# Row maxima split into two fp16 parts in four copies, subtracted in 32-row matmul tiles

## The chip, the cores and the metric

The program runs on one NeuronCore of a Trainium2 chip. The metric is the device time of one execution in microseconds (us). Three timed executions of the kernel before stand at 318.47, 320.69 and 321.5 us. A change of about 1% (3.2 us) is what a measurement of this kernel can tell from no change.

## What is computed

The input is 16 sequences of 256 tokens by 128 channels. Each goes through a layer norm, a linear attention with random features, a second layer norm with a residual, a feed-forward part with a spike count, and a last layer norm with a residual. What the change touches are the features of the queries and keys:

```python
def favor_features(data, proj):
    dn = data / math.sqrt(hd)
    norm_sq = 0.5 * jnp.sum(dn * dn, axis=-1, keepdims=True)
    comb = jnp.einsum('bhnd,md->bhnm', dn, proj) - norm_sq
    comb = comb - jnp.max(comb, axis=-1, keepdims=True)
    return jnp.exp(comb) / math.sqrt(m) + EPS
q_p = favor_features(q, projection_matrix)
k_p = favor_features(k, projection_matrix)
kv = jnp.einsum('bhnm,bhnv->bhmv', k_p, v)
out = jnp.einsum('bhnm,bhmv->bhnv', q_p, kv)
```

There are 16 heads of 8 channels and 64 features for each head. So a sequence has 256 x 16 maxima for the queries and as many for the keys, and each is subtracted from 64 numbers ahead of the exponential.

## The kernel before

Every engine has its own instruction stream, written out by hand, and all order between engines is by semaphores. A software pipeline of six stages runs over the 16 sequences: in one slot of the program each engine does stage 0 of one sequence, stage 1 of the one before it, and so on (`s.active(k)` asks if stage k has a sequence in this slot). The first six slots are written out, the middle ones are a loop of two slots, and the last ones are written out again. In the middle a slot is the same piece of work each time.

The names: `stack` holds the projected queries and keys as fp16 high and low parts, `pst` the projection matrix. `wide[0..2]` are three PSUM tensors of 128 x 1024 fp32 (two banks each), `m0` and `m1` are one bank each.

What happens to the maxima in a slot:

1. `features` (L605 to L612, TensorE, four 128 x 256 matmuls) makes the scores with tokens on the partitions. VectorE takes the maxima of 16 heads by a reduction (`maxima`, L815) into `nmax_q` and `nmax_k`, negated.
2. GpSimd splits each fp32 maximum into three bf16 parts (`split`, L401 to L415): copy, subtract, copy, subtract. They stand in 48 of the 128 columns of `parts_q` or `parts_k`; the other columns are zero. It does so once in a slot for the queries (both 128-token tiles at once) and once for each of the two key tiles.
3. TensorE transposes the parts (L740 for the queries, L629 for the keys), ScalarE copies them to SBUF (`parts_qt` L519, `parts_kt` L558).
4. TensorE subtracts: a matmul of the parts with `ind`, a matrix of zeros and ones, adds the negated maxima to the scores that lie in PSUM. For the keys that is `sub_max_k` (L631), two matmuls of 512 columns for a tile; for the queries `features_t` (L614), where the scores are made anew in transposed form (L621), each of four followed by its subtraction (L623), 256 columns each. `features_t` runs twice in a slot, for half 0 and half 1.
5. ScalarE takes the exponential into `eq_t` (L565) and `ek` (L573).

Other lines that matter: the transpose of the attention's output L751, its copy `att_t` by ScalarE (L527), its projection L762, the bias add `a_sb` by VectorE (L863); the statistics of VectorE (L807, L812) with GpSimd's part of the norms (L389 to L399, L433); the masking `kvt` by VectorE (L902) and its transpose L691; the matmuls in column tiles of 32, L678 and L708 (`tile_position=(0, c * PW)`), which run four at a time on 32 columns of the array each; the feed-forward's matmuls L725 and L771. The wait that stands ahead of half 0 on TensorE reads:

```python
                    pe.wait_ge(s_ptq_sb, b3 + 1)
                    wait(pe, s_relu, b5 + 1)
                    wait(pe, s_maxq, 2 * (b3 + 1))
                    features_t(s, 3, 0)
```

Of the kernel before, what the change touches and what calls it, by code (L numbers as in the profile page):

```python
# [18 lines left out]
F16 = mybir.dt.float16  # L19
BF16 = mybir.dt.bfloat16  # L20
ALU = mybir.AluOpType
ACT = mybir.ActivationFunctionType
AX_X = mybir.AxisListType.X

P = 128
# [4 lines left out]

SPLIT_SCALE = 64.0


# [22 lines left out]
def sandwich_kernel(nc, x, qkv_w, qkv_b, proj_w, proj_b, pm, w_fc, w_proj, const, indicator, out):  # L56
    NB, N, D = x.shape
    M, HD = pm.shape
    H = D // HD
# [20 lines left out]
    with ExitStack() as ctx:  # L80
        def sb(name, shape, dt=F32):
            return ctx.enter_context(nc.sbuf_tensor(name, shape, dt))
# [8 lines left out]
        kv_mask = cst[:, P + HG + 2:]  # L91
        ident_bf = sb("ident_bf", [P, P], BF16)
        ind = sb("ind", [P, HM], F16)
# [34 lines left out]
        parts_qt = sb("parts_qt", [P, N], BF16)  # L128
        parts_kt = sb("parts_kt", [P, N], BF16)
        ek = sb("ek", [P, NT, NP, MW])  # L130
# [163 lines left out]
        N_CONST = 8  # L294
        ZEROED = 10

# [70 lines left out]
        def _(pool):  # L367

            pool.memset(parts_q[:, :, :], 0.0).then_inc(s_zero, 1)
            pool.memset(parts_k[:, :, :], 0.0).then_inc(s_zero, 1)  # L370
            for i in range(2):
                pool.memset(vaug[i][:, :, :, :], 0.0).then_inc(s_zero, 1)
            pool.memset(ek[:, :, :, 2 * M:MW], EPS8).then_inc(s_zero, 1)
            pool.memset(neg_half[:, :], -0.5).then_inc(s_zero, 1)
            pool.wait_ge(s_zero, 6)
            for i in range(2):
# [25 lines left out]
            def split(nm, rem, parts, lo_t, hi_t, s_split, first):  # L402

                n = nm[:, lo_t:hi_t, :]
                r = rem[:, lo_t:hi_t, :]
                a = [parts[:, lo_t:hi_t, H * i:H * (i + 1)] for i in range(3)]
                settle(pool)
                pool.tensor_copy(a[0], n).then_inc(s_split, 1)
                pool.wait_ge(s_split, first + 1)
                pool.tensor_tensor(r, n, a[0], ALU.subtract).then_inc(s_split, 1)  # L410
                pool.wait_ge(s_split, first + 2)
                settle(pool)
                pool.tensor_copy(a[1], r).then_inc(s_split, 1)
                pool.wait_ge(s_split, first + 3)
                pool.tensor_tensor(a[2], r, a[1], ALU.subtract).then_inc(s_split, 1)  # L415

            def body(s):
# [26 lines left out]
                if s.active(2):  # L444
                    pool.wait_ge(s_maxq, 2 * b2 + 2)
                    wait(pool, s_ptq, b2)
                    split(nmax_q, rem_q, parts_q, 0, NT, s_spq, 4 * b2)

            def split_k(b, t):
                pool.wait_ge(s_maxk, 2 * b + t + 1)  # L450
                if t == 0:
                    wait(pool, s_ptk, 2 * b)
                split(nmax_k, rem_k, parts_k, t, t + 1, s_spk, 8 * b + 4 * t)

# [4 lines left out]
        def _(act):  # L459
# [6 lines left out]
            act.activation(wv_t[:, :], wide[0][:, 2 * P:3 * P], ACT.Copy).then_inc(s_wcopy, 1)  # L466
            act.activation(ident_bf[:, :], ident, ACT.Copy).then_inc(s_wcopy, 1)

# [10 lines left out]
            def body(s):  # L479
# [36 lines left out]
                if s.active(3):  # L516
                    act.wait_ge(s_ptq, b3 + 1)
                    wait(act, s_qt, 2 * b3)
                    act.activation(parts_qt[:, :], m0[:, 0:N // 2].bitcast(BF16), ACT.Copy).then_inc(s_ptq_sb, 1)  # L519
                if s.active(5):  # L520
# [34 lines left out]
            def copy_parts_k(m, b, t):  # L555
                act.wait_ge(s_ptk, 2 * b + t + 1)
                wait(act, s_ksub, 2 * b + t - 1)
                act.activation(parts_kt[:, t * P:(t + 1) * P], m[:, 0:P // 2].bitcast(BF16),  # L558
                               ACT.Copy).then_inc(s_ptk_sb, 1)
# [20 lines left out]
        def _(pe):  # L580
# [45 lines left out]

            def parts_k_t(m, t):

                pe.transpose(m[:, 0:P // 2].bitcast(BF16), parts_k[:, t, :], ident_bf[:, :]).then_inc(s_ptk, 1)  # L629

            def sub_max_k(s, lag, t):  # L631

                b = s.seq(lag)
                w = wide[(1 - s.par(lag) + t) % 2]
                pe.wait_ge(s_ptk_sb, 2 * b + t + 1)
                for c in range(2):
                    mm = pe.matmul(w[:, c * 512:(c + 1) * 512], parts_kt[:, t * P:(t + 1) * P],  # L637
                                   ind[:, c * 512:(c + 1) * 512], start=False, stop=True, skip_group_check=True)
                mm.then_inc(s_ksub, 1)

            def body(s):
                b0, b1, b2, b3, b4, b5 = (s.seq(k) for k in range(6))
                if s.active(4):
                    sub_max_k(s, 4, 0)
                    pe.wait_ge(s_spk, 8 * b4 + 8)
                    wait(pe, s_a, b4)
                    parts_k_t(m1, 1)
# [87 lines left out]
                if s.active(3):  # L735
                    pe.wait_ge(s_spq, 4 * b3 + 4)
                    wait(pe, s_vsb, 2 * done(b2 + 1))
                    wait(pe, s_xn2t, b5 + 1)
                    for t in range(NT):
                        mm = pe.transpose(m0[:, t * P // 2:(t + 1) * P // 2].bitcast(BF16), parts_q[:, t, :],  # L740
                                          ident_bf[:, :])
# [3 lines left out]
                    pe.wait_ge(s_spk, 8 * b3 + 4)  # L745
                    wait(pe, s_ptq_sb, b3 + 1)
                    parts_k_t(m0, 0)
# [31 lines left out]
        def _(dve):  # L779
# [38 lines left out]
            def body(s):  # L818
                b0, b1, b2, b3, b4, b5 = (s.seq(k) for k in range(6))
                if s.active(3):  # L820
                    wait(dve, s_spq, 4 * b3)
# [8 lines left out]
                if s.active(3):  # L830
                    wait(dve, s_spk, 8 * b3)
                    dve.wait_ge(s_ck, 2 * b3 + 1)
                    maxima(wide[1 - s.par(3)], nmax_k, 0, s_maxk)
# [111 lines left out]
```

## Time and profile before

| what | value |
|---|---|
| three timed executions | 318.47, 320.69, 321.5 us |
| span of the profiled execution, first to last instruction | 316.3 us |
| what lies around the span, by the three times | 2.2, 4.4 and 5.2 us |
| busy TensorE matmul | 248.1 us, 78% |
| busy TensorE weight loads | 182.0 us, 58% |
| busy VectorE | 204.8 us, 65% |
| busy ScalarE | 185.8 us, 59% |
| busy GpSimd | 182.9 us, 58% |
| mean granted TensorE clock | 0.953 |

The profiled execution has no device time of its own in the record; its span is what is known of it, so the table gives the timed executions beside it. A busy share is a mean over the whole span. In the rows further down the columns of a timeline are: start in us, duration in us, engine, line, operation, output<-inputs, shape and count, and in brackets the idle time ahead of it with what ended it. PE is TensorE, PEld its weight loads, ACT ScalarE, DVE VectorE, POOL GpSimd. A matmul's duration holds the latency of its pipeline too: how often one can start is read from the starts, not from the durations. An fp32 matmul stands as two records.

### The profile page before, as it was taken

To read this page: it belongs to the slowest core of one execution; us is meant where nothing else is said; L and a number is where in the kernel's file an instruction comes from. 1 tells how busy PE (TensorE), PEld (TensorE's weight loads), DVE (VectorE), ACT (ScalarE), POOL (GpSimd) and SP (SyncE) were. 2 spreads that over 40 slices of the span, in tenths; PEclk is the share of its full clock that TensorE was granted. 3 is DMA by queue.
4 is the path that set the end of the run, shared out by engine and by line. 5 is a ranking of instruction groups with operands and counts; after the bars stand their busy time and mean duration, and the time that the engine had idled before them with its cause. 6 is when DMAs were issued, how large, how long until landed. Compare 5 with 4: busy or idle time off the path is not lost. (4 is left out here: it accounts for less than half of the span.)

```text
span 316.3 us, 7755 instructions
## 1 busy us (share of the span) xinstructions
PE 248.1 (78%) x2190; PEld 182.0 (58%) x2190; DVE 204.8 (65%) x697; ACT 185.8 (59%) x360; POOL 182.9 (58%) x526
## 2 busy tenths in 40 slices
PE   1658887989888988898989898988979797773450
PEld 1435555757576757575758575766757574643340
DVE  1453857687868787868687777778686867615102
ACT  2335475848584857676766766666758565633130
POOL 4104265576766666767676766767576657553503
PEclk9995999999999999999999999999999999979556
DMA  3542403013130404040504031312222221010000
GB/s 89 177 141 58 119 20 117 2 50 103 35 115 17 133 0 149 0 149 0 150 1 142 7 115 34 100 50 82 68 66 69 67 69 33 2 34 2 17 0 17
DMA packets 29331, 20.56 MB, mean 65 GB/s; under 512 B 2816, under 2 KB 29056, under 8 KB 29312
## 3 DMA queue, kind: packets, MB, share of 16 engines
q1 hardware_dynamic: 29312, 20.33, 21.7%
q8 instruction: 9, 0.15, 0.2%
q14 instruction: 10, 0.08, 0.1%
HBM read 14.03 MB, written 6.29 MB: 64 GB/s over the span
## 5 line engine op out<-in xcount | busy, mean ns | idle before, releaser
L392 POOL TENSOR_TENSOR rstd<-var,neg_half 128x2 f32<-128x2 f32 x64 | 45.6, 713 | 5.3
L389 POOL TENSOR_SCALAR var<-mv 128x2 f32<-128x2 f32 x64 | 14.7, 229 | 58.1 <-DVE mv L812 38.0
L815 DVE TENSOR_REDUCE nmax_k<-wide 128x16 f32<-128x1024 f32 x32 | 38.8, 1214 | 1.4 <-PE wide L610 1.4
L815 DVE TENSOR_REDUCE nmax_q<-wide 128x16 f32<-128x1024 f32 x32 | 37.6, 1216 | 0.0
L610 PE MATMUL wide<-pst,stack 128*128 128x256 f16 x256 | 37.2, 276 | 0.0
L771 PE MATMUL m<-wpr_t,hsq 128*128 128x128 f32 x256 | 32.8, 284 | 2.2 <-ACT hsq L523 2.2
L565 ACT ACTIVATE eq_t<-wide 128x1024 f32<-128x1024 f32 x32 | 33.2, 1036 | 0.4 <-PE wide L623 0.4
L725 PE MATMUL wide<-xn_t,wfc_t 128*128 128x256 f32 x128 | 33.0, 404 | 0.5 <-ACT xn_t L502 0.5
L771 PEld LDWEIGHTS m<-wpr_t,hsq 128*128 128x128 f32 x256 | 31.4, 200 | 2.9 <-ACT hsq L523 2.9
L552 ACT ACTIVATE xn<-x,shift,rstd 128x128 f32<-128x128 f32 x32 | 14.0, 485 | 32.2 <-POOL shift L395 32.2
L573 ACT ACTIVATE ek<-wide 128x1024 f32<-128x1024 f32 x32 | 31.0, 1026 | 0.0
L514 ACT ACTIVATE relu<-wide 128x1024 f32<-128x1024 f32 x16 | 16.4, 1023 | 24.2 <-PE wide L725 24.2
L621 PE MATMUL wide<-stack,pst 128*128 128x256 f16 x128 | 30.4, 277 | 0.0
L623 PE MATMUL wide<-parts_qt,ind 128*128 128x256 bf16 x128 | 30.4, 277 | 0.0
L883 DVE SCALAR_TENSOR_TENSOR cnt<-y_sb,cnt 128x128 f32<-128x128 f32 x128 | 28.7, 293 | 0.1
L725 PEld LDWEIGHTS wide<-xn_t,wfc_t 128*128 128x128 f32 x128 | 24.7, 203 | 5.1 <-issue 1.2
L610 PEld LDWEIGHTS wide<-pst,stack 128*128 128x128 f16 x256 | 22.2, 98 | 7.5 <-issue 3.0
L399 POOL TENSOR_SCALAR x1n<-a_sb,nmean,rstd 128x128 f32<-128x128 f32 x32 | 22.4, 705 | 3.5 <-POOL rstd L392 3.5
L691 PE MATMUL m<-cst,kvt 128*128 128x128 f32 x32 | 7.0, 299 | 20.1 <-DVE kvt L902 20.1
L812 DVE BATCH_NORM_AGGREGATE mv<-st 128x2 f32<-128x6 f32 x128 | 15.9, 165 | 10.3 <-DVE st L807 2.6
L508 ACT ACTIVATE out_t<-m,kv_sum 128x256 f32<-128x256 f32 x32 | 13.4, 470 | 14.1 <-DVE kv_sum L829 10.6
L637 PE MATMUL wide<-ind,parts_kt 128*128 128x512 f16 x64 | 20.0, 396 | 1.1 <-ACT parts_kt L558 1.1
(97 smaller groups left out, 526.0 us busy)
## 6 DMA issues: line engine op xcount, KB each, us to landing
stack<-parts_dram SPq DMA_DIRECT2D x64, 128.0 KB, 2.5
xin<-in_L_attn_x_dram SPq DMA_DIRECT2D x16, 128.0 KB, 2.3
parts_dram<-hi SPq DMA_DIRECT2D x16, 128.0 KB, 1.9
parts_dram<-lo SPq DMA_DIRECT2D x16, 128.0 KB, 2.1
xres<-in_L_attn_x_dram SPq DMA_DIRECT2D x16, 128.0 KB, 2.3
out_dram<-xo SPq DMA_DIRECT2D x16, 128.0 KB, 1.9
w_raw<-in_L_ffn_W_fc_dram SPq DMA_DIRECT2D x1, 256.0 KB, 5.1
w_raw<-in_L_ffn_W_proj_dram SPq DMA_DIRECT2D x1, 256.0 KB, 5.2
```

Of the source, the lines that this page charges most:

```text
L392: pool.tensor_tensor(rstd[k][:, :], var[k][:, :], neg_half[:, :], ALU.pow).then_inc(s_rstd[k], 1)
L399: pool.tensor_scalar(dst, src, nmean[k][:, t:t + 1], rstd[k][:, t:t + 1], ALU.add, ALU.mult).then_inc(done_sem, 1)
L565: act.activation(eq_t[:, 4 * j:4 * j + 4, :], wide[2][:, :].rearrange("p (c n) -> p c n", c=4), ACT.Exp, scale=EXP_SCALE).then_inc(s_expq, 1)
L573: act.activation(ek[:, t, :, 0:2 * M], w[:, :].rearrange("p (n c) -> p n c", n=NP), ACT.Exp, scale=EXP_SCALE).then_inc(s_expk, 1)
L610: mm = pe.matmul(w[:, g * GW:(g + 1) * GW], stack[p][:, g, j, t * P:(t + 1) * P], pst[:, :], start=(g % 2 == 0), stop=False, skip_group_ch ...
L621: pe.matmul(o, pst[:, e * P:(e + 1) * P], stack[p][:, g, 0, :], start=(i % 2 == 0), stop=False, skip_group_check=True)
L623: mm = pe.matmul(o, ind[:, pair * P:(pair + 1) * P], parts_qt[:, :], start=False, stop=True, skip_group_check=True)
L637: mm = pe.matmul(w[:, c * 512:(c + 1) * 512], parts_kt[:, t * P:(t + 1) * P], ind[:, c * 512:(c + 1) * 512], start=False, stop=True, skip_ ...
L725: mm = pe.matmul(wide[2][:, c * N:(c + 1) * N], wfc_t[:, c, :], xn2_t[:, :], start=True, stop=True)
L771: mm = pe.matmul(m0[:, t * D:(t + 1) * D], hsq[:, c, t * P:(t + 1) * P], wpr_t[:, c, :], start=(c == 0), stop=(c == FC - 1))
L815: dve.tensor_reduce(nm[:, t, :], w[:, :].rearrange("p (h m) -> p h m", h=H), AX_X, ALU.max, negate=True).then_inc(s_done, 1)
L883: dve.scalar_tensor_tensor(dst, y, thresholds[n], last, ALU.is_gt, ALU.add).then_inc(s_cnt, 1)
```

## The change

The maxima are scaled by 1/64 and split into two fp16 parts, not three bf16 parts. The parts of 16 heads are 32 columns, and GpSimd writes them four times side by side, so that all 128 columns are used and nothing has to be zeroed. After the transpose the same 32 rows stand in each of the four 32-row groups of the partitions. `ind` holds 64 at the matching places. The subtracting matmuls then take only 32 rows: row group 0 for the first PSUM bank and row group 1 (rows 32 to 63) for the second. In `features_t` the four score matmuls come first and the four subtractions after them, in the order bank 0, bank 1, bank 0, bank 1.

```diff
-        parts_q = sb("parts_q", [P, NT, P], BF16)
-        parts_k = sb("parts_k", [P, NT, P], BF16)
+        parts_q = sb("parts_q", [P, NT, 4, 2, H], F16)
+        parts_k = sb("parts_k", [P, NT, 4, 2, H], F16)
...
-            pool.memset(parts_q[:, :, :], 0.0).then_inc(s_zero, 1)
-            pool.memset(parts_k[:, :, :], 0.0).then_inc(s_zero, 1)
...
-                n = nm[:, lo_t:hi_t, :]
-                r = rem[:, lo_t:hi_t, :]
-                a = [parts[:, lo_t:hi_t, H * i:H * (i + 1)] for i in range(3)]
+                tiles = hi_t - lo_t
+                n = rem[:, lo_t:hi_t, :].unsqueeze(2).broadcast_to([P, tiles, 4, H])
+                a = [parts[:, lo_t:hi_t, :, i, :] for i in range(2)]
+                settle(pool)
+                pool.tensor_scalar(rem[:, lo_t:hi_t, :], nm[:, lo_t:hi_t, :], 1.0 / MAX_SCALE, 1.0, ALU.mult,
+                                   ALU.mult).then_inc(s_split, 1)
+                pool.wait_ge(s_split, first + 1)
                 settle(pool)
                 pool.tensor_copy(a[0], n).then_inc(s_split, 1)
-                pool.wait_ge(s_split, first + 1)
-                pool.tensor_tensor(r, n, a[0], ALU.subtract).then_inc(s_split, 1)
                 pool.wait_ge(s_split, first + 2)
-                settle(pool)
-                pool.tensor_copy(a[1], r).then_inc(s_split, 1)
-                pool.wait_ge(s_split, first + 3)
-                pool.tensor_tensor(a[2], r, a[1], ALU.subtract).then_inc(s_split, 1)
+                pool.tensor_tensor(a[1], n, a[0], ALU.subtract).then_inc(s_split, 1)
...
-                for i in range(NP // 2):
-                    pair = half * (NP // 2) + i
+                pairs = [half * (NP // 2) + i for i in range(NP // 2)]
+                for i, pair in enumerate(pairs):
                     g, e = pair // 2, pair % 2
-                    o = wide[2][:, i * N:(i + 1) * N]
-                    pe.matmul(o, pst[:, e * P:(e + 1) * P], stack[p][:, g, 0, :],
+                    pe.matmul(wide[2][:, i * N:(i + 1) * N], pst[:, e * P:(e + 1) * P], stack[p][:, g, 0, :],
                               start=(i % 2 == 0), stop=False, skip_group_check=True)
-                    mm = pe.matmul(o, ind[:, pair * P:(pair + 1) * P], parts_qt[:, :], start=False,
-                                   stop=True, skip_group_check=True)
+
+                for i in (0, 2, 1, 3):
+                    row = 32 * (i // 2)
+                    mm = pe.matmul(wide[2][:, i * N:(i + 1) * N],
+                                   ind[row:row + 32, pairs[i] * P:(pairs[i] + 1) * P], parts_qt[row:row + 32, :],
+                                   start=False, stop=True, skip_group_check=True)
                 mm.then_inc(s_qt, 1)
...
                 for c in range(2):
-                    mm = pe.matmul(w[:, c * 512:(c + 1) * 512], parts_kt[:, t * P:(t + 1) * P],
-                                   ind[:, c * 512:(c + 1) * 512], start=False, stop=True, skip_group_check=True)
+                    row = 32 * c
+                    mm = pe.matmul(w[:, c * 512:(c + 1) * 512], parts_kt[row:row + 32, t * P:(t + 1) * P],
+                                   ind[row:row + 32, c * 512:(c + 1) * 512], start=False, stop=True,
+                                   skip_group_check=True)
                 mm.then_inc(s_ksub, 1)
```

On TensorE, around half 0 of `features_t` in the first slot where all of it is there, the kernel before has these rows (`att` is the attention's output, L751 and L762 are its transpose and projection):

```order
L751 MATMUL m<-cst,att 128x128 [waits s_att]
L751 MATMUL m<-cst,att 128x128
L621 MATMUL wide<-stack,pst 128x256 [waits s_maxq,s_ptq_sb]
L623 MATMUL wide<-parts_qt,ind 128x256
L621 MATMUL wide<-stack,pst 128x256
L623 MATMUL wide<-parts_qt,ind 128x256
L621 MATMUL wide<-stack,pst 128x256
L623 MATMUL wide<-parts_qt,ind 128x256
L621 MATMUL wide<-stack,pst 128x256
L623 MATMUL wide<-parts_qt,ind 128x256
L762 MATMUL m<-wp_t,att_t 128x128 [waits s_attt_sb]
```

The changed kernel has this at the same place (L617 is the score matmul, L622 the subtraction, L765 the projection):

```order
L754 MATMUL m<-cst,att 128x128 [waits s_att]
L754 MATMUL m<-cst,att 128x128
L617 MATMUL wide<-stack,pst 128x256 [waits s_maxq,s_ptq_sb]
L617 MATMUL wide<-stack,pst 128x256 x3
L622 MATMUL wide<-parts_qt,ind 128x256 x4
L765 MATMUL m<-wp_t,att_t 128x128 [waits s_attt_sb]
```

The eight alternating matmuls have become four and four; the waits and what stands around them are as before.

On GpSimd, the end of a slot in the kernel before, where the queries' maxima are split behind the output's add (`cn` and `xo`, the last norm and the residual):

```order
L399 TENSOR_SCALAR cn<-cnt,nmean,rstd 128x128 x2
L443 TENSOR_TENSOR xo<-cn,x_0 128x256
L408 CAST parts_q<-nmax_q 128x2x16
L410 TENSOR_TENSOR rem_q<-nmax_q,parts_q 128x32
L413 CAST parts_q<-rem_q 128x2x16
L415 TENSOR_TENSOR parts_q<-rem_q,parts_q 128x2x16
```

The same place in the changed kernel:

```order
L397 TENSOR_SCALAR cn<-cnt,nmean,rstd 128x128 x2
L440 TENSOR_TENSOR xo<-cn,x_0 128x256
L406 TENSOR_SCALAR rem_q<-nmax_q 128x32
L410 CAST parts_q<-rem_q 128x8x16
L412 TENSOR_TENSOR parts_q<-rem_q,parts_q 128x8x16
```

Four operations on 32 elements a partition have become one on 32 and two on 128; for a key tile it is four on 16 against one on 16 and two on 64.

## Rows read from the trace of the kernel before

**Rows 1.** Timeline of TensorE, one slot in the middle (projection to projection)

```profile
153.79 0.22 PE L629 MATMUL m<-ident_bf,parts_k 128*128 128x128 bf16 x1 [0.49 <-ACT parts_qt L519]
...
154.15 0.27 PE L621 MATMUL wide<-stack,pst 128*128 128x256 f16 x1
154.26 0.27 PE L623 MATMUL wide<-parts_qt,ind 128*128 128x256 bf16 x1
...
155.02 0.61 PE L762 MATMUL m<-wp_t,att_t 128*128 128x128 f32 x4
155.47 1.95 PE L771 MATMUL m<-wpr_t,hsq 128*128 128x128 f32 x16
157.26 0.59 PE L637 MATMUL wide<-ind,parts_kt 128*128 128x512 f16 x2
157.69 0.22 PE L629 MATMUL m<-ident_bf,parts_k 128*128 128x128 bf16 x1
...
160.79 0.27 PE L623 MATMUL wide<-parts_qt,ind 128*128 128x256 bf16 x1
160.99 1.09 PE L678 MATMUL m<-ek,vaug 128*32 128x129 f32 x32
162.01 1.13 PE L610 MATMUL wide<-pst,stack 128*128 128x256 f16 x8
164.25 0.44 PE L691 MATMUL m<-cst,kvt 128*128 128x128 f32 x2 [1.11 <-DVE kvt L902]
...
166.42 0.71 PE L717 MATMUL m<-wv_t,xn_t 128*128 128x128 f32 x4
166.97 1.89 PE L725 MATMUL wide<-xn_t,wfc_t 128*128 128x256 f32 x8
...
169.14 0.27 PE L740 MATMUL m<-ident_bf,parts_q 128*128 128x128 bf16 x2
...
171.58 0.61 PE L762 MATMUL m<-wp_t,att_t 128*128 128x128 f32 x4
```

**Rows 2.** Timeline of VectorE, the same slot

```profile
155.67 0.42 DVE L863 TENSOR_TENSOR a_sb<-m,bp 128x256 f32<-128x256 f32 x1 [0.72 <-PE m L762]
...
161.17 0.49 DVE L807 BATCH_NORM_STATS2 st<-x 128x6 f32<-128x128 f32 x2 [1.15 <-POOL x L433]
```

**Rows 3.** Timeline of GpSimd, the same slot

```profile
157.20 0.23 POOL L389 TENSOR_SCALAR var<-mv 128x2 f32<-128x2 f32 x1 [0.92 <-DVE mv L812]
...
168.18 0.24 POOL L415 TENSOR_TENSOR parts_q<-rem_q,parts_q 128x32 bf16<-128x32 f32 x1
...
169.67 0.22 POOL L415 TENSOR_TENSOR parts_k<-rem_k,parts_k 128x16 bf16<-128x16 f32 x1
```

**Rows 4.** Timeline of ScalarE, the copy ahead of the projection

```profile
168.90 1.02 ACT L514 ACTIVATE relu<-wide 128x1024 f32<-128x1024 f32 x1 [1.41 <-PE wide L725]
...
171.03 0.39 ACT L527 ACTIVATE att_t<-m 128x256 f32<-128x256 f32 x1
```

**Rows 5.** Timeline of TensorE, 162.0 to 162.3 us, the last four column tiles

```profile
161.79 0.29 PE L678 MATMUL m<-ek,vaug 128*32 128x129 f32 x4
```

**Rows 6.** Timeline of TensorE, the fill of the pipeline and its end

```profile
27.80 1.06 PE L637 MATMUL wide<-ind,parts_kt 128*128 128x512 f16 x2
...
297.69 3.78 PE L725 MATMUL wide<-xn_t,wfc_t 128*128 128x256 f32 x8 [0.47 <-ACT xn_t L502]
```

**Rows 7.** Groups by form, GpSimd (busy us, mean ns of one | idle before)

```profile
L399 POOL TENSOR_SCALAR x1n<-a_sb,nmean,rstd 128x128 f32<-128x128 f32 x32 | 22.4, 705 | 3.5 <-POOL rstd L392 3.5
...
L410 POOL TENSOR_TENSOR rem_k<-nmax_k,parts_k 128x16 f32<-128x16 f32 x32 | 7.0, 219 | 2.6
...
L408 POOL CAST parts_k<-nmax_k 128x16 bf16<-128x16 f32 x32 | 6.3, 196 | 9.4 <-DVE nmax_k L815 7.6 <-issue 1.3
...
L410 POOL TENSOR_TENSOR rem_q<-nmax_q,parts_q 128x32 f32<-128x32 f32 x16 | 3.9, 245 | 1.3
...
L408 POOL CAST parts_q<-nmax_q 128x32 bf16<-128x32 f32 x16 | 3.3, 209 | 22.3 <-DVE nmax_q L815 22.3
```

More of the change, by code:

```diff
@@ L19 @@
 F16 = mybir.dt.float16
-BF16 = mybir.dt.bfloat16
 ALU = mybir.AluOpType
@@ L31 @@
 SPLIT_SCALE = 64.0
+MAX_SCALE = 64.0
 def spike_thresholds():
@@ L91, in sandwich_kernel @@
         kv_mask = cst[:, P + HG + 2:]
-        ident_bf = sb("ident_bf", [P, P], BF16)
+        ident_half = sb("ident_half", [P, P], F16)
         ind = sb("ind", [P, HM], F16)
@@ L125, in sandwich_kernel @@
         rem_k = sb("rem_k", [P, NT, H])
-        parts_q = sb("parts_q", [P, NT, P], BF16)
-        parts_k = sb("parts_k", [P, NT, P], BF16)
-        parts_qt = sb("parts_qt", [P, N], BF16)
-        parts_kt = sb("parts_kt", [P, N], BF16)
+        parts_q = sb("parts_q", [P, NT, 4, 2, H], F16)
+        parts_k = sb("parts_k", [P, NT, 4, 2, H], F16)
+        parts_qt = sb("parts_qt", [P, N], F16)
+        parts_kt = sb("parts_kt", [P, N], F16)
         ek = sb("ek", [P, NT, NP, MW])
@@ L294, in sandwich_kernel @@
         N_CONST = 8
-        ZEROED = 10
+        ZEROED = 8
         @block.sync
@@ L374, in _ @@
             pool.memset(neg_half[:, :], -0.5).then_inc(s_zero, 1)
-            pool.wait_ge(s_zero, 6)
+            pool.wait_ge(s_zero, 4)
             for i in range(2):
@@ L446, in body @@
                     wait(pool, s_ptq, b2)
-                    split(nmax_q, rem_q, parts_q, 0, NT, s_spq, 4 * b2)
+                    split(nmax_q, rem_q, parts_q, 0, NT, s_spq, 3 * b2)
             def split_k(b, t):
@@ L452, in split_k @@
                     wait(pool, s_ptk, 2 * b)
-                split(nmax_k, rem_k, parts_k, t, t + 1, s_spk, 8 * b + 4 * t)
+                split(nmax_k, rem_k, parts_k, t, t + 1, s_spk, 6 * b + 3 * t)
             slots(pool, body)
@@ L518, in body @@
                     wait(act, s_qt, 2 * b3)
-                    act.activation(parts_qt[:, :], m0[:, 0:N // 2].bitcast(BF16), ACT.Copy).then_inc(s_ptq_sb, 1)
+                    act.activation(parts_qt[:, :], m0[:, 0:N // 2].bitcast(F16), ACT.Copy).then_inc(s_ptq_sb, 1)
                 if s.active(5):
@@ L644, in body @@
                     sub_max_k(s, 4, 0)
-                    pe.wait_ge(s_spk, 8 * b4 + 8)
+                    pe.wait_ge(s_spk, 6 * b4 + 6)
                     wait(pe, s_a, b4)
@@ L735, in body @@
                 if s.active(3):
-                    pe.wait_ge(s_spq, 4 * b3 + 4)
+                    pe.wait_ge(s_spq, 3 * b3 + 3)
                     wait(pe, s_vsb, 2 * done(b2 + 1))
@@ L739, in body @@
                     for t in range(NT):
-                        mm = pe.transpose(m0[:, t * P // 2:(t + 1) * P // 2].bitcast(BF16), parts_q[:, t, :],
-                                          ident_bf[:, :])
+                        mm = pe.transpose(m0[:, t * P // 2:(t + 1) * P // 2].bitcast(F16), parts_q[:, t, :, :, :].rearrange("p r s h -> p (r s h)"),
+                                          ident_half[:, :])
                     mm.then_inc(s_ptq, 1)
@@ L744, in body @@
                     features(s, 3, 1, 1, wide[s.par(3)], s_ck)
-                    pe.wait_ge(s_spk, 8 * b3 + 4)
+                    pe.wait_ge(s_spk, 6 * b3 + 3)
                     wait(pe, s_ptq_sb, b3 + 1)
@@ L820, in body @@
                 if s.active(3):
-                    wait(dve, s_spq, 4 * b3)
+                    wait(dve, s_spq, 3 * b3)
                     dve.wait_ge(s_cq, 2 * b3 + 1)
@@ L830, in body @@
                 if s.active(3):
-                    wait(dve, s_spk, 8 * b3)
+                    wait(dve, s_spk, 6 * b3)
                     dve.wait_ge(s_ck, 2 * b3 + 1)
@@ L929 @@
     indicator = _np.zeros((128, 16, 64), _np.float16)
-    for part in range(3):
-        indicator[16 * part + _np.arange(16), _np.arange(16)] = 1
+    for part in range(8):
+        indicator[16 * part + _np.arange(16), _np.arange(16)] = MAX_SCALE
     nc = _bacc.Bacc("TRN2", target_bir_lowering=False, num_devices=1)
```

7 lines of the change are left out of this document (4 added, 3 removed).

## The prediction

> **What bounds the kernel now.** The chain that ended last shows only the last microseconds of the pipeline, so I read the timeline of TensorE in a middle slot first, then those of the engines that it waits for. The reader is to see two things there. A slot lasts 16.56 us, from one projection L762 at 155.02 to the next at 171.58 [rows 1]. And TensorE waits in few places of it: 0.49 us for ScalarE's copy `parts_qt` ahead of L629, and 1.11 us for VectorE's `kvt` ahead of L691 [rows 1]. It is not idle often, but it isn't the bound alone either: the slot is a ring that goes through all four engines.
>
> I follow the ring from L629. TensorE does L629, L751, the eight matmuls of half 0 of `features_t`, and L762. VectorE's `a_sb` has waited 0.72 us for that projection [rows 2]. Its statistics go to GpSimd, whose `var` has waited 0.92 us for them [rows 3]. GpSimd makes x, and VectorE's statistics of x have waited 1.15 us for it [rows 2]. Behind these in VectorE's queue stand the statistics of the count, `lo` and `kvt`, and for `kvt` TensorE waits 1.11 us [rows 1]. Then TensorE runs L691 to L725 without a long stop, and ScalarE's `relu` has waited 1.41 us for L725 [rows 4]; `parts_qt` stands behind `relu`, and TensorE waits 0.49 us for it. The ring closes.
>
> So of the places that the change touches, only half 0 of `features_t`, between L751 and L762, lies on the ring. Half 1 and both `sub_max_k` lie between L762 and L691, where TensorE has 1.11 us to spare. All three splits on GpSimd lie beside other work, with the spare time counted below.
>
> **TensorE, half 0.** Before: from the first L621 at 154.15 to L762 at 155.02 are 0.87 us for eight matmuls, 0.11 us each, as the next start at 154.26 shows too [rows 1]. After: four score matmuls, 0.44. Then the four subtractions, which can run two at a time if the two row groups work side by side: two rounds, 0.22. The trace has no row tiles, but it has column tiles, and what entering and leaving them costs is read there. Entering: the last L623 starts at 160.79 and L678 at 160.99 [rows 1], 0.20 us where 0.11 would do, so 0.09 is lost. L678 is 32 records in eight rounds of four; the last round starts at 161.79 [rows 5], so a round is (161.79 - 160.99)/7 = 0.114 us for 129 fp32 columns, and the four do run side by side. Leaving: from 161.79 to L610 at 162.01 [rows 1, 5] are 0.22 us where 0.11 would do, so 0.11 is lost. There is one more item: behind half 0 comes L762, an fp32 matmul. In the ordinary case its four records take 155.47 - 155.02 = 0.45 us; L717, which has the same shape but stands behind the column tiles L708, takes 166.97 - 166.42 = 0.55 [rows 1]. So 0.10 more, for weights that could not be loaded ahead. The sum after: 0.44 + 0.09 + 0.22 + 0.11 + 0.10 = 0.96 us against 0.87: **0.09 us more** on the ring in each slot.
>
> The Trainium skill says in "TensorEngine Tiling (Array Packing)", Key Properties, that a change of the tiling mode, not merely of the tile, drains TensorE. By that rule the 0.20 us of entering and leaving hold for row tiles as they do for the column tiles that the trace shows; without it the visit would cost 0.66 us, not 0.96.
>
> Both ends of this term. Below: nothing is lost at the borders, and half 0 takes 0.44 + 0.22 = 0.66, which is 0.21 less. But L762 also waits for `att_t`, which ScalarE ends at 171.03 + 0.39 = 171.42 against the start of L762 at 171.58 [rows 1, 4], so at most about 0.1 of the gain can be used (0.16, less the hand-over between the engines); `att_t` stands behind `hsq`, which is behind `parts_qt` and `relu`. Above: the two row groups don't run side by side, 0.44 more for the four subtractions instead of 0.22, which makes 0.31 more. I take the middle value, as it is built from the rows of the same kind of border.
>
> How often: half 0 and L762 stand in the same slot 15 times (16 sequences, and the first sequence's half 0 has no projection beside it). 15 x 0.09 = **1.4 us**.
>
> **TensorE, off the ring.** A pair of `sub_max_k` takes 157.69 - 157.26 = 0.43 us [rows 1]; after, one length of 512 columns, 0.22, and the borders, 0.20: 0.42. Half 1 gains more, since behind it L678 makes a border anyway: 0.44 + 0.09 + 0.22 against 0.87, some 0.1 less. Both lie ahead of a wait of 1.11 us, so a tenth either way turns into more or less waiting for `kvt`. If that cover were gone, it would be 0.1 us a slot. The exponentials behind them start at most 0.1 us earlier or later, and ScalarE comes to them late.
>
> **The fill.** In the first slots TensorE runs at the lower of its two clock levels: the pair of L637 at 27.80 takes 1.06 us against 0.59 [rows 6, 1]. There a length of 512 columns is worth 0.43 and the borders still some 0.2, so a visit gains about 0.2 us. One such visit is likely to lie on the path. I take **-0.2 us**, with 0 and -0.4 as bounds.
>
> **GpSimd.** A copy of 16 elements takes 196 ns and one of 32 takes 209, so 0.8 ns an element; a subtraction takes 219 and 245, so 1.6 ns an element [rows 7]. Queries, after: a scaling of 32 elements, some 0.25 (an estimate between the copy's 0.21 and the subtraction's 0.245); a copy of 128, 209 + 96 x 0.8 = 0.29; a subtraction of 128, 245 + 96 x 1.6 = 0.40. Together 0.94 us, against 0.209 + 0.245 twice = 0.91, and one hand-over less. Keys, per tile: 0.22 + 0.24 + 0.30 = 0.76 against 0.83. So nothing on the whole. Above: the largest price of an element that the trace shows is that of `x1n`, 705 ns for 128, (705 - 209)/96 = 5 ns for each beyond 32. At 5 ns the queries' split takes 0.25 + 0.69 + 0.73 = 1.67 us, 0.76 more than before, and a key tile's 0.22 + 0.44 + 0.46 = 1.12, 0.29 more. I take the lower price, since its slope is that of the same operations on the same tiles. Below there is at most a saved hand-over, which nothing waits for. The cover: `parts_q` ends at 168.42 and L740 starts at 169.14, 0.72 to spare; `parts_k` of tile 0 ends at 169.89, and L629 waits for `parts_qt` till 153.79 + 16.56 = 170.35, 0.46 to spare; all three splits together have the 0.92 us ahead of `var` [rows 1, 3]. So what I expect is hidden. Fewer memory clears at the start are hidden by the first loads.
>
> The copies on ScalarE, the transposes and their shapes are the same as before.
>
> **The sum.** 1.4 - 0.2 = +1.2 us. It is counted on the span of 316.3 us; the profile gives no device time for that execution, and the timed ones are 2.2 to 5.2 us above it. I add it to their median: 320.69 + 1.2 = 321.9 us. A measurement of this kernel tells from no change about 1%, 3.2 us, so this is **no change**.
>
> **The rivals.**
> *No borders.* Row tiles enter and leave at no cost. For it: the trace holds no row tile, so that their borders cost anything is taken over from another kind. Against it: the 0.20 us at the column tiles. The gain is held at 0.1 a slot by `att_t`: 15 x 0.1 + 0.4 = 1.9 us less, 318.8 us. Chance 0.2.
>
> *Not side by side, slower.* The change doesn't do what it says: the two row groups follow each other. For it: the trace shows only column groups side by side, and each subtraction needs weights of 128 columns, where a column tile needs 32. Against it: the weights of L610 with 128 columns are loaded in time at one matmul each 0.11 us. Price: 0.31 us more in half 0, 15 x 0.31 = 4.7 us, and half 1 and `sub_max_k` with 0.2 more each stay under the 1.11. 325.4 us. It decides from 0.22 us on for the two rounds that don't overlap. Chance 0.12.
>
> *GpSimd becomes late, slower.* At 5 ns an element the queries' and the first key tile's split end 0.76 + 0.29 = 1.05 us later, and L629 has 0.46 to spare: 0.59 us a slot, 8.9 us, on top of the 1.2: 330.8 us. It decides from 2.9 ns an element on, where the 288 elements more use up the 0.46. For it: `x1n` at 705 ns, while VectorE works beside it. Against it: the slope of the splits' own rows. Chance 0.05.
>
> *The clock at the end.* In the last slot the matmuls run at the lower level, L725 in 3.78 us against 1.89 [rows 1, 6]. Whether a burst there falls into the lower level moves with small shifts; one burst is worth 1.9 us in either direction, and a second one, L771, goes with it. It widens each case; as a case of its own, with 3 us or more, it has 0.09, half of it on each side.
>
> **How the numbers follow.** The forecast has 0.54, the rivals 0.2, 0.12, 0.05 and 0.09. The range has to hold the forecast and the first two rivals: 318.0 to 325.5 us leaves out GpSimd's case, a part of the clock's, and the outer tails of the spread of single times (3 us between the three before). Faster by over 1% (under 317.5): 0.07, from the clock and a tail of the first rival. Slower by over 1% (over 323.9): 0.18, from the second and third and a tail of the forecast. Within: 0.75.
>
> **What would show it.** In a middle slot of the changed kernel: the four L622 in two rounds, 0.11 us apart, with two starts close together in each; 0.20 us and not 0.11 from the last L617 to the first L622; 0.96 us from the first L617 to L765; a slot of 16.65 us; `kvt` still waited for, 1.1 to 1.3 us; GpSimd's copy and subtraction of 128 elements at 0.29 and 0.40 us. Wrong would be the prediction if the ring leaves half 0, that is if the wait for `kvt` or the 0.72 of `a_sb` vanishes, or if the four L622 start 0.11 us apart one by one.

## The result, and the profile after

The changed kernel takes 323.87 us (median of 4, 323.76 to 325.4) beside 319.58 us of the kernel before (4, 317.57 to 321.5): ratio 1.0145, 95% interval 1.0088 to 1.0203. When it was timed again, in the experiments, the ratio was 1.0126 (1.0067 to 1.0186). It is slower, by 4.3 us, and by 4.0 us as the second ratio gives it, where 1.2 us were forecast. Both intervals lie above 1, and both begin under 1.01.

| | before | after |
|---|---|---|
| span of the profiled execution | 316.3 us | 321.9 us |
| its device time | not in the record | 323.95 us |
| busy TensorE matmul | 248.1 us | 251.9 us |
| busy GpSimd | 182.9 us | 181.3 us |
| mean granted TensorE clock | 0.953 | 0.943 |

First the middle slot. This is the timeline of TensorE in the changed kernel, from one projection (now L765) to the next; it answers to [rows 1].

```profile
158.99 0.22 PE L629 MATMUL m<-ident_half,parts_k 128*128 128x128 f16 x1 [0.49 <-ACT parts_qt L516]
...
159.36 0.60 PE L617 MATMUL wide<-stack,pst 128*128 128x256 f16 x4
159.89 0.39 PE L622 MATMUL wide<-parts_qt,ind 32*128 32x256 f16 x4
160.21 0.71 PE L765 MATMUL m<-wp_t,att_t 128*128 128x128 f32 x4
160.76 1.95 PE L774 MATMUL m<-wpr_t,hsq 128*128 128x128 f32 x16
...
169.55 0.44 PE L694 MATMUL m<-cst,kvt 128*128 128x128 f32 x2 [1.07 <-DVE kvt L905]
...
176.85 0.71 PE L765 MATMUL m<-wp_t,att_t 128*128 128x128 f32 x4
```

The same engine, cut down to 159.88 to 160.0 us, shows single records:

```profile
159.68 0.27 PE L617 MATMUL wide<-stack,pst 128*128 128x256 f16 x1
159.89 0.28 PE L622 MATMUL wide<-parts_qt,ind 32*128 32x256 f16 x2
```

The last score starts at 159.68 and the first subtraction at 159.89: 0.21 us where 0.11 is usual between two of the same kind. The row from 159.89 on holds two subtractions in 0.28 us, where one takes 0.27: they start together; all four and the way out take 160.21 - 159.89 = 0.32. The projection's four records take 0.55 (160.76 - 160.21), not 0.45. Its weights are seen on the queue of the weight loads, in the kernel before (first row, against its L762 at 155.02) and in the changed one:

```profile
154.92 0.53 PEld L762 LDWEIGHTS m<-wp_t,att_t 128*128 128x128 f32 x4
...
160.21 0.52 PEld L765 LDWEIGHTS m<-wp_t,att_t 128*128 128x128 f32 x4 [0.21 <-ACT att_t L524]
```

Before, the first load starts 0.10 us ahead of the projection; now it starts with it, at 160.21. `att_t` is not what holds it: it ends at 160.07, 0.14 us earlier, where 0.06 us was enough before (154.86 to 154.92).

From the first score to L765 are 0.85 us, with the 0.10 of the projection 0.95, against 0.96 forecast and 0.87 before. The slot is 176.85 - 160.21 = 16.64 us, forecast 16.65. The wait for `kvt` is still there, 1.07 us.

The other engines of that slot, VectorE and then GpSimd, against [rows 2, 3]:

```profile
160.96 0.42 DVE L866 TENSOR_TENSOR a_sb<-m,bp 128x256 f32<-128x256 f32 x1 [0.80 <-PE m L765]
...
166.46 0.49 DVE L810 BATCH_NORM_STATS2 st<-x 128x6 f32<-128x128 f32 x2 [1.15 <-POOL x L430]
```

```profile
162.49 0.23 POOL L387 TENSOR_SCALAR var<-mv 128x2 f32<-128x2 f32 x1 [1.14 <-DVE mv L815]
```

`a_sb` waits 0.80 us where it waited 0.72. `var` waits 1.14 where it waited 0.92: `a_sb` comes later behind the projection, and the split of the key tile ahead of `var` is done sooner. The ring stands. GpSimd's new operations, from the groups by form (busy us, mean ns of one):

```profile
L412 POOL TENSOR_TENSOR parts_k<-rem_k,parts_k 128x64 f16<-128x64 f32 x32 | 9.8, 305 | 2.7
L410 POOL CAST parts_k<-rem_k 128x64 f16<-128x64 f32 x32 | 7.6, 236 | 5.4 <-POOL rem_k L406 5.4
L412 POOL TENSOR_TENSOR parts_q<-rem_q,parts_q 128x128 f16<-128x128 f32 x16 | 6.9, 429 | 1.4
...
L410 POOL CAST parts_q<-rem_q 128x128 f16<-128x128 f32 x16 | 4.6, 289 | 2.7 <-POOL rem_q L406 2.7
```

They cost 0.305, 0.236, 0.429 and 0.289 us; the forecast had 0.30, 0.24, 0.40 and 0.29.

So the middle is as forecast, and most of the 5.6 us by which the spans differ is to be found elsewhere. The first transpose of the queries' parts and three projections of the kernel before, from its timeline of TensorE (the first two and the fifteenth):

```profile
24.96 0.37 PE L740 MATMUL m<-ident_bf,parts_q 128*128 128x128 bf16 x2 [3.11 <-DVE vaug L839]
...
40.29 0.61 PE L762 MATMUL m<-wp_t,att_t 128*128 128x128 f32 x4
...
55.95 0.61 PE L762 MATMUL m<-wp_t,att_t 128*128 128x128 f32 x4
...
269.69 0.61 PE L762 MATMUL m<-wp_t,att_t 128*128 128x128 f32 x4
```

And of the changed kernel:

```profile
26.10 0.37 PE L743 MATMUL m<-ident_half,parts_q 128*128 128x128 f16 x2 [2.97 <-DVE vaug L842]
...
43.28 0.71 PE L765 MATMUL m<-wp_t,att_t 128*128 128x128 f32 x4
...
60.65 0.71 PE L765 MATMUL m<-wp_t,att_t 128*128 128x128 f32 x4
...
275.42 0.71 PE L765 MATMUL m<-wp_t,att_t 128*128 128x128 f32 x4
```

| stretch | before | after | difference |
|---|---|---|---|
| start to first transpose of `parts_q` | 24.96 | 26.10 | +1.14 |
| to the first projection | 15.33 | 17.18 | +1.85 |
| to the second | 15.66 | 17.37 | +1.71 |
| 13 slots, to the fifteenth | 213.74 | 214.77 | +1.03 |
| to the end of the span | 46.6 | 46.5 | -0.1 |

The 13 slots give 0.08 us each. The first line is no effect of the change: both kernels run again, without an edit, show 25.87 (before) and 25.89 (after) there. It is TensorE's speed near 18 us, as the same four fp32 matmuls show in the kernel before and in the changed one:

```profile
18.14 1.10 PE L663 MATMUL m<-xn_t,wqk_t 128*128 128x256 f32 x4 [0.56 <-ACT xn_t L543]
...
18.33 2.05 PE L666 MATMUL m<-xn_t,wqk_t 128*128 128x256 f32 x4 [0.56 <-ACT xn_t L540]
```

The kernel before, run again, has 2.05 us there as well. These are the times of the two levels, though the profile's column for the clock reads 1.00 there in both. So 1.1 us of the 5.6 is chance in this pair of profiles. What is left, 3.6 us, lies between 26 and 61 us. The windows of the kernel before show TensorE's clock there (columns: stretch, its length, busy us and instructions of PE, PEld, DVE, ACT and POOL, granted clock, DMA share, GB/s):

```profile
24.00:30.00 6.00, 5.04 (x22) 2.66 (x22) 2.68 (x8) 2.99 (x8) 3.41 (x14) 0.50 0.25 67
30.00:36.00 6.00, 5.96 (x77) 4.19 (x75) 3.41 (x8) 3.86 (x7) 0.00 (x0) 0.97 0.31 91
...
52.00:58.00 6.00, 5.51 (x46) 4.93 (x45) 3.36 (x11) 4.36 (x8) 2.71 (x11) 1.00 0.01 3
```

The same windows of the changed kernel:

```profile
24.00:30.00 6.00, 3.31 (x19) 1.73 (x20) 3.82 (x9) 2.04 (x5) 3.79 (x13) 0.64 0.38 109
30.00:36.00 6.00, 5.99 (x45) 3.55 (x48) 0.88 (x2) 4.64 (x8) 0.00 (x0) 0.50 0.10 30
...
52.00:58.00 6.00, 5.48 (x32) 3.78 (x33) 3.01 (x6) 1.96 (x7) 3.05 (x10) 0.72 0.44 125
```

Both kernels fall to 1.2 GHz (0.50) at about 24 to 26 us, in the 3 us in which TensorE waits for VectorE (3.11 and 2.97 us, in the rows of L740 and L743). The kernel before is back at 2.4 GHz near 30.4 us. The changed one stays down for all of 30 to 36, with TensorE busy for 5.99 of the 6.00 us, and falls a second time at 53.

### The profile page after: what moved, and what is told of

It reads as the page before. It is cut to its first block and busy times, and to the rows that moved or that the text cites. A ratio compares the mean times of both kernels' runs of the same rounds, so it can differ in the third digit from the quotient of the medians.

```text
span 321.9 us, 7675 instructions
## 1 busy us (share of the span) xinstructions
PE 251.9 (78%) x2190; PEld 174.5 (54%) x2190; DVE 205.0 (64%) x697; ACT 185.5 (58%) x360; POOL 181.3 (56%) x476
## 5 line engine op out<-in xcount | busy, mean ns | idle before, releaser
L607 PE MATMUL wide<-pst,stack 128*128 128x256 f16 x256 | 39.5, 282 | 0.2
L607 PEld LDWEIGHTS wide<-pst,stack 128*128 128x128 f16 x256 | 22.9, 101 | 9.5 <-ACT eq_t L562 3.8
L666 PE MATMUL m<-xn_t,wqk_t 128*128 128x256 f32 x64 | 20.9, 455 | 2.9 <-ACT xn_t L540 2.9
L897 DVE SCALAR_TENSOR_TENSOR lo<-m,bq,hi 128x256 f16<-128x256 f32 x32 | 13.8, 471 | 11.4 <-ACT hi L485 8.3
L617 PE MATMUL wide<-stack,pst 128*128 128x256 f16 x128 | 20.1, 282 | 0.0
```

The costliest lines, as they stand in the source:

```text
L607: mm = pe.matmul(w[:, g * GW:(g + 1) * GW], stack[p][:, g, j, t * P:(t + 1) * P], pst[:, :], start=(g % 2 == 0), stop=False, skip_group_ch ...
L617: pe.matmul(wide[2][:, i * N:(i + 1) * N], pst[:, e * P:(e + 1) * P], stack[p][:, g, 0, :], start=(i % 2 == 0), stop=False, skip_group_che ...
L666: mm = pe.matmul(m0[:, j * N:(j + 1) * N], wqk_t[:, j, :], xn_t[:, :], start=True, stop=True)
```

## The experiments

Theory A: where the clock falls and rises is a matter of the chip's own timing, and either kernel can meet it. Theory B: the 32-row tiles in the fill keep it down. Theory C: the fill (the first slots, in which not every stage has a sequence yet) is longer for another reason, the split. "Clock" below is the granted clock of an execution, and spans are those of single executions.

**Both kernels again.** No edit.

> The kernel before, unchanged, so that each of its executions is listed with its span and granted clock. Theory A (the fill's clock is a matter of where the chip's own timing falls, and either kernel can meet it): its executions spread over some 3 to 4 us, and the long ones have the lower mean clock, about 0.935 against 0.95; ratio to the kernel before 1.00. Theory B (the 32-row tiles themselves keep TensorE's clock down in the fill): the executions of this kernel have a clock of 0.95 throughout, and what spread they have has nothing to do with it.

> The changed kernel, unchanged. Both theories: 323 to 325 us, 1.01 to 1.015 of the kernel before. Theory A expects some executions with a clock near 0.95 and a time near 321; theory B expects none.

Before: 320.17 us, ratio 0.9993 (0.9955 to 1.003), spans 315.4 to 318.7 at 0.95 to 0.96. The 29 executions of the kernel before beside them span 314.9 to 320.6, and the nine from 319.2 on have 0.945 to 0.948. After: 323.86 us, one span of 319.1 at 0.955, the other six from 321.6 to 322.2 at 0.934 to 0.943. So both kernels vary from execution to execution, as A says, but not alike: of 11 executions of the changed kernel 10 span over 321 us, of 41 of the kernel before none. That speaks against A alone, and B's "none" for short ones of the changed kernel is wrong too. The one short execution is the one that was profiled, and its windows show a low stretch that ends near 34.5 us; from 36 to 70 us the clock is 1.00:

```profile
24.00:30.00 6.00, 2.67 (x20) 1.42 (x20) 3.61 (x9) 2.24 (x5) 3.81 (x13) 0.80 0.35 107
30.00:36.00 6.00, 5.87 (x54) 3.40 (x53) 1.32 (x5) 4.42 (x8) 0.00 (x0) 0.63 0.14 41
```

This pair of profiles starts alike (25.87 and 25.89 us) and differs by 2.5 us of span (319.1 and 316.6): 1.1 us in the 13 slots and 1.2 us from the transpose to the second projection.

**The idle stretch filled.** Into both kernels:

```diff
+                if s.first(3):
+                    for _ in range(14):
+                        pe.matmul(m1[:, 0:P], cst[:, 0:P], cst[:, 0:P], start=True, stop=True)
                 if s.active(3):
                     pe.wait_ge(s_spq, 4 * b3 + 4)
```

> The kernel before with 14 extra fp32 matmuls of 128x128 into the bank m1, which is free then, in the one stretch of the fill where TensorE waits 3.1 us for VectorE ahead of L740 of the first sequence with stage 3. They are extra work whose result nobody reads. If the fall of the clock to the lower level there comes from that idle stretch, the level stays at 2.4 GHz from 24 to 30 us, half 0 of the first sequence takes 0.9 us and not 1.7, and the time falls by 1 to 2 us: 317 to 319 us. If other work bounds the fill, nothing changes.

> The changed kernel with the same 14 extra matmuls in the same stretch, whose result nobody reads. Theory A (ring plus clock): with the fill at the upper level the changed kernel is slower than the kernel before with the same matmuls by the ring alone, 15 x 0.09 = 1.4 us (0.4%), so 318 to 320.5 us. Theory B (row tiles hold the clock down): a low stretch appears all the same behind it, and it stays 3 us or more above warm_before. Theory C (the rest comes from the splits on GpSimd in the fill): the clock is up and the difference is still 4 us.

318.31 us (ratio 0.995, 0.9908 to 0.9992) and 320.62 us (1.0045, 1.0002 to 1.0088). In both profiles the clock is 1.00 from 24 to 58 us. This is the changed kernel with the extra matmuls:

```profile
24.00:30.00 6.00, 4.53 (x43) 3.58 (x41) 3.83 (x9) 2.01 (x5) 3.82 (x13) 1.00 0.40 109
30.00:36.00 6.00, 5.58 (x66) 3.45 (x69) 2.54 (x8) 4.73 (x9) 0.00 (x0) 1.00 0.23 67
```

Its span is 317.8 us against 316.4 of the other: 1.4 us, of which the ring has 1.0 in the 13 slots. The medians still differ by 2.3 us, so nearly half of the difference of 4 is gone with the low stretch, and 0.9 us are not explained by the two profiles. C is out: with the clock up, from the transpose of `parts_q` to the first projection it takes 41.13 - 26.32 = 14.81 us with the new split and tiles and 41.00 - 25.93 = 15.07 with the old.

**All 128 rows.** The four copies and the fp16 split stay:

```diff
-                                   ind[row:row + 32, pairs[i] * P:(pairs[i] + 1) * P], parts_qt[row:row + 32, :],
+                                   ind[:, pairs[i] * P:(pairs[i] + 1) * P], parts_qt[:, :],
...
-        indicator[16 * part + _np.arange(16), _np.arange(16)] = MAX_SCALE
+        indicator[16 * part + _np.arange(16), _np.arange(16)] = MAX_SCALE / 4
```

> The changed kernel with its subtractions on all 128 rows again (ind holds 16 in place of 64, so that the four copies add up); the fp16 split in four copies and the order of the matmuls stay. Ring theory: no border, half 0 back at 8 x 0.11 = 0.87 us, a middle slot of 16.55 us, so 1.4 us less than the changed kernel. If the 32-row tiles also hold the fill at the lower clock (theory B), the time falls by 3 to 4 us to 320 us and the low stretch ends near 31 us as in the kernel before; if the split on GpSimd is what lengthens the fill (theory C), the fill stays long and the time is 322.5 us.

320.13 us, ratio 0.9992 (0.9957 to 1.0027). A middle slot is 172.53 - 155.97 = 16.56 us. The whole loss is in the row tiles; the split costs nothing that can be told from zero. Its windows are to be kept beside those further down:

```profile
24.00:30.00 6.00, 3.89 (x20) 2.22 (x20) 3.83 (x9) 2.02 (x5) 3.81 (x13) 0.72 0.38 109
30.00:36.00 6.00, 5.59 (x66) 3.81 (x69) 2.54 (x8) 4.72 (x9) 0.00 (x0) 1.00 0.21 66
```

**One row group.**

```diff
-                    row = 32 * (i // 2)
+                    row = 0
...
-                    row = 32 * c
+                    row = 0
```

> The changed kernel with both subtractions of a pair on row group 0, so that no two can run side by side; the borders stay. If the row groups run side by side in the changed kernel, the four L622 take 0.44 us here and 0.22 there: half 0 is 0.22 us longer on the ring, a slot 16.87 us, 15 x 0.22 = 3.3 us more than the changed kernel, 327 us. If they did not run side by side in it, no difference.

Its timeline of TensorE:

```profile
159.17 0.60 PE L617 MATMUL wide<-stack,pst 128*128 128x256 f16 x4
159.71 0.60 PE L622 MATMUL wide<-parts_qt,ind 32*128 32x256 f16 x4
160.24 0.71 PE L765 MATMUL m<-wp_t,att_t 128*128 128x128 f32 x4
...
177.09 0.71 PE L765 MATMUL m<-wp_t,att_t 128*128 128x128 f32 x4
```

From L622 to L765 it takes 0.53 us, not 0.32, and the slot is 16.85 us, not 16.64. So the two groups do run side by side in the changed kernel, and 0.21 us in half 0 come out as 0.21 in the slot: the ring goes through it. The median is 324.36 us (1.0153, 1.0081 to 1.0224), not 327: this profile has one low stretch in the fill and not two, and 4 executions are few. The slot decides, not the median.

**Only half 0 on 128 rows.**

```diff
-                    row = 32 * (i // 2)
+                    rows = slice(0, P) if half == 0 else slice(32 * (i // 2), 32 * (i // 2) + 32)
...
+    indicator[32:, 0:8] = 0
```

> The changed kernel with only half 0 of features_t on all 128 rows (the indicator's rows from 32 on are zero for the heads of half 0, so one copy counts); half 1 and the keys keep their 32-row tiles. Ring theory: half 0 is the only place on the ring, so a middle slot is 16.55 us as before although three quarters of the change stay; 1.4 us less than the changed kernel, 322.4 us. Rival (every border costs, wherever it stands): three of four kinds of visit remain, so less than 0.4 us is won.

```profile
157.78 0.61 PE L765 MATMUL m<-wp_t,att_t 128*128 128x128 f32 x4
...
174.34 0.61 PE L765 MATMUL m<-wp_t,att_t 128*128 128x128 f32 x4
```

16.56 us a slot, with half 1 and the keys still in row tiles: the borders off the ring cost nothing there. The time is 320.41 us (1.0022, 0.9992 to 1.0053), 2 us better than expected. Why is open: that half 0 of the first sequence is on full rows too would be one reason, but in this profile the clock is low till near 34 us and once more from 51 to 54 us all the same.

**The first sequence alone.** `fill_full` has full rows for the first sequence and tiles for the 15 others, `fill_tiles` the reverse, `fill_one` is `fill_tiles` with row group 0 alone:

```diff
-                    row = 32 * (i // 2)
+                    rows = slice(0, P) if s.first(lag) else slice(32 * (i // 2), 32 * (i // 2) + 32)
...
-                    row = 32 * c
+                    rows = slice(0, P) if s.first(lag) else slice(32 * c, 32 * c + 32)
```

> The changed kernel with all 128 rows for the first sequence alone (ScalarE's copies take a quarter of it, so the four copies add up); all 15 others keep their 32-row tiles, so the middle slots stay at 16.64 us. Theory B (32-row tiles in the fill hold TensorE's clock at the lower level): the low stretch ends near 31 us as in the kernel before, and 1.5 to 2.5 us are won, 321.5 us. Theory A (the chip's own timing) or C (the split): nothing changes, 323.8 us.

> The mirror of fill_full: all 128 rows for every sequence but the first, which alone keeps the 32-row tiles. Middle slots 16.55 us. Theory B (32-row tiles in the fill keep TensorE's clock at the lower level): a low stretch that ends behind 33 us, where full_rows has it end before 31, and 1.5 to 2.5 us more than full_rows, 322 to 322.5 us. Theory A (the chip's own timing): 320.2 us like full_rows.

> fill_tiles with row group 0 alone for the first sequence, so that its subtractions take the time of the full-row ones and TensorE has no more idle time in the fill than full_rows has; only the number of rows in use differs (32 of 128), and the borders. If it is the 32 rows that keep the clock at the lower level: a low stretch that ends near 35 us and a median of 321.5 to 322.5 us, as in fill_tiles. If it is the time that the side-by-side subtractions no longer fill: the low stretch ends before 32 us and the median is that of full_rows, 320.2 us.

| kernel | first sequence | others | median | ratio to before (95%) |
|---|---|---|---|---|
| full_rows | 128 rows | 128 rows | 320.13 | 0.9992 (0.9957 to 1.0027) |
| fill_full | 128 rows | 32, two groups | 320.72 | 1.0012 (0.9979 to 1.0046) |
| fill_tiles | 32, two groups | 128 rows | 321.82 | 1.0066 (1.0027 to 1.0106) |
| fill_one | 32, one group | 128 rows | 322.44 | 1.012 (1.0079 to 1.0161) |

Fill_full keeps the slot of 16.64 us (172.28 - 155.64) in the middle and wins back 3.1 us of the changed kernel's time by its first sequence. Its windows:

```profile
24.00:30.00 6.00, 5.15 (x22) 2.85 (x23) 2.54 (x8) 3.24 (x8) 3.33 (x12) 0.50 0.24 66
30.00:36.00 6.00, 5.96 (x76) 4.13 (x75) 3.52 (x8) 3.72 (x6) 0.00 (x0) 0.95 0.33 104
```

Fill_tiles in the same windows looks like the changed kernel:

```profile
24.00:30.00 6.00, 3.38 (x19) 1.79 (x20) 3.75 (x9) 2.11 (x5) 3.80 (x13) 0.63 0.39 109
30.00:36.00 6.00, 5.98 (x49) 3.49 (x48) 0.88 (x2) 4.58 (x8) 0.00 (x0) 0.51 0.12 35
```

Fill_one tells whether it is the time which side-by-side subtractions leave empty (0.59 us ahead of L629 in the changed kernel) or the 32 rows. It has no such gap, and TensorE is busy without a break:

```profile
30.00:36.00 6.00, 6.00 (x33) 3.15 (x36) 0.87 (x2) 4.11 (x8) 0.00 (x0) 0.50 0.08 25
```

The clock stays at the lower level, until behind 39 us. In the profile of full_rows, whose matmuls start within 0.2 us of the same times from 26 to 30 us, it is up by 30 us. So it is the 32-row form of the subtractions, not the missing work, that goes with the long low stretch. Whether it is the rows in use or the borders that come with them is not separated: fill_one has both. And busy time is taken from records whose ends are modelled.

All profiles side by side (the low stretch is the first one behind 22 us, in whole us, from windows of 2 us; the last column goes from the first transpose of `parts_q` to the first projection):

| first sequence | kernel | low stretch | to the first projection |
|---|---|---|---|
| 128 rows, 14 extra matmuls | warm_before; warm_early | none | 15.07; 14.84 |
| 32 rows, 14 extra matmuls | warm_after; warm_half0 (half 0 on 128) | none | 14.81; 15.04 |
| 128 rows | full_rows | 3 | 15.03 |
| 128 rows | before; again; fill_full | 7; 7; 7 | 15.33; 15.52; 15.45 |
| 32 rows | changed kernel again | 7 | 16.57 |
| 32 rows | changed kernel; fill_tiles; one_group | 10; 10; 10 | 17.18; 17.18; 17.60 |
| 32 rows but for half 0 | half0_full | 10 | 16.71 |
| 32 rows | fill_one | 14 | 19.00 |

Without the extra matmuls, every profile with row tiles in the first sequence is longer here than every one without them, by 1.0 us at the least. In one of the six with row tiles, the changed kernel run again, the low stretch is not longer but later: it begins near 27.6 us. The second low stretch, near 53 us, is in the changed kernel, in half0_full and in fill_tiles, where all sequences but the first are on 128 rows, and not in the others; what brings it is open.

Its length varies between executions of one kernel: of 12 executions of fill_tiles four span 321.8 us and more at a clock of 0.937 to 0.938, the others 318.0 to 320.2.

**Both causes out at once.** Half0_full with the 14 extra matmuls.

> half0_full with the 14 extra matmuls in the idle stretch of the fill (their result is read by nobody): no border on the ring and no low stretch near 25 us. Both parts of the explanation taken out at once: 318.3 us like warm_before, though three of the four kinds of 32-row visits remain. If borders off the ring cost after all, 319.5 us.

320.55 us (1.0028, 0.9994 to 1.0062): the expectation of 318.3 missed. From the first to the fourteenth projection its profile is that of warm_before (213.72 us against 213.76), and the clock is 1.00 till 58 us. It loses later, near 265 us:

```profile
264.91 1.94 PE L711 MATMUL m<-eq_t,kvb 128*32 128x256 f32 x16
266.78 2.31 PE L728 MATMUL wide<-xn_t,wfc_t 128*128 128x256 f32 x8
```

L711 takes 1.94 us against 1.07 in a middle slot, and the slot 17.17 us against 15.76 in warm_before. The profile of full_rows has such a stretch at the same place without any row tile (a slot of 17.37 us), so a profile can't say whether row tiles make it more frequent. The medians (2.2 us between warm_half0 and warm_before) would fit that; it was not tested by itself, and it may be the 0.9 us left open above.

**The projection earlier.** An attempt at a faster version, from warm_before:

```diff
+                if between:
+                    between()
+                for i, pair in enumerate(pairs):
+                    mm = pe.matmul(wide[2][:, i * N:(i + 1) * N], ind[:, pair * P:(pair + 1) * P], parts_qt[:, :],
...
-                    features_t(s, 3, 0)
+                    features_t(s, 3, 0, project if s.active(4) else None)
```

> warm_before (bf16 split, all 128 rows, the 14 extra matmuls) with the projection issued between the four scores and the four subtractions of half 0, and ScalarE's copy att_t ahead of hsq. If half 0 and the copy bound the ring as the prediction has it, the projection starts 0.65 us and not 1.15 us after L751 and up to 0.2 us a slot is won, 3 us: 315 to 316.5 us. If the feed-forward, whose square now starts up to 1 us later, takes over the ring: 318.3 us or more.

318.83 us (0.9974, 0.9938 to 1.001), no better than warm_before. The projection starts 0.64 us behind the first score where it took 0.87. It is 0.92 us behind L751's transpose and not 0.65, as it now waits for `att_t`. The slot is 172.16 - 155.62 = 16.54 us: 0.02 won, not 0.2. On VectorE one sees why:

```profile
159.32 0.39 DVE L888 TENSOR_SCALAR cnt<-y_sb 128x128 f32<-128x128 f32 x2 [0.82 <-ACT y_sb L537]
159.62 2.45 DVE L891 SCALAR_TENSOR_TENSOR cnt<-y_sb,cnt 128x128 f32<-128x128 f32 x8
162.00 0.47 DVE L815 BATCH_NORM_STATS2 st<-x 128x6 f32<-128x128 f32 x2
```

The feed-forward's result comes later, the count behind it ends at 162.0, and the statistics of x wait for it and no longer for GpSimd. A second ring through the feed-forward lay close behind the first.

## Why the prediction was right or wrong

- **The ring** was right: half 0 adds 0.08 us a slot (forecast 0.09), in 15 slots 1.2 us. Its parts were right too: 0.21 us to enter, two at a time, 0.10 for the fp32 weights behind, which are loaded with the projection and no longer ahead of it. One_group and half0_full show that the ring goes through this visit and not through the other three.
- **The drain.** The row tiles cost at their borders what the column tiles had cost. The Trainium skill's sentence that a change of tiling mode drains TensorE ("TensorEngine Tiling (Array Packing)", Key Properties) agrees with the trace: 0.21 us between starts where 0.11 is usual.
- **GpSimd** was right: 0.429 us at most for one operation (forecast 0.40), all of it covered; full_rows has the new split at a ratio of 0.9992.
- **The fill** is the step that failed. "One such visit is likely to lie on the path. I take -0.2 us" priced the subtractions' shorter time with the clock taken as given. With the clock up in both, the stretch is 0.26 us shorter (14.81 us against 15.07); that is near -0.2, but the term was priced at the lower level, so the agreement is luck. The clock did not stay as it was: the low stretch goes on from 30 to 36 us and may come a second time, and the two stretches to the second projection cost 3.6 us in this pair of profiles, 1.2 in the other, where -0.2 was forecast. By the medians fill_full, with one sequence of sixteen on full rows, wins 3.1 us back. Two things stay open: why 32 rows hold the level longer, and 0.9 us of the difference with the extra matmuls.
- **The rivals.** "Not side by side" is refuted, "no borders" and "GpSimd becomes late" too. "The clock at the end" named the clock, which was the right mechanism, at the wrong place, and as chance of either sign, where the change itself loads it to one side.
- **The forecast** of no change missed: the difference is 1.45% and, measured again, 1.26%, more than the 1% that was set, though neither interval rules 1% out (they begin at 1.0088 and 1.0067). The time of 323.87 us is only 2.0 us above the forecast's 321.9, because the forecast was added to 320.69 us and the kernel before has a median of 319.58 with its fourth execution: the change itself was missed by 3.1 us. The range, 318.0 to 325.5, held the time by luck: it reached so far because "not side by side", which did not happen, had stretched it upward.

## What to carry to other kernels

Row tiles save TensorE's time only where the saved rounds exceed the two borders; here 0.22 us were saved and 0.20 paid, with 0.10 more for fp32 weights that could not be loaded ahead. Before pricing matmuls in a stretch at the lower clock, ask whether the change alters when the clock comes back: here the level was worth more than the instructions. And filling one idle stretch of 3 us ahead of it, with matmuls that nobody reads, gave the kernel before a ratio of 0.995 (0.9908 to 0.9992). A single pair of profiles is not enough for this: one of the two had won 1.1 us at 18 us by chance.

## What the runs showed of the hardware

In fill_one, with the first sequence's subtractions on 32 rows, the level of 1.2 GHz (0.50) outlasted 6.00 us in which the profile shows TensorE busy without a break, from 30 to 36 us; in full_rows, with 128 rows, it had ended near 30 us. The Trainium skill says in "TensorE: Matmul & The Clock Gate", Part 1, that the lower level is the default and activity releases it; the extra matmuls of warm_before agree, with a clock of 1.00 from 24 to 30 us where it was 0.50. Fill_one agrees less well: its 6.00 busy us did not release the level.
